# Mamba scan in a fused kernel: states summed by a tree on VectorE, B and C spread by two broadcast transfers, and 80 instead of 56 value tiles projected in layer 0

## The chip, the core and the metric

One core of a Trainium2 chip runs the whole model in one launch. Its engines are TensorE (PE, matrix products; weight loads are listed as PEld), VectorE (DVE), ScalarE (ACT), GpSimd (POOL) and SyncE (SP), each with a queue of its own that it works off in order; they meet at semaphores only. Transfers are issued from SP, ScalarE and GpSimd. The metric is the time of one execution on the device in microseconds, as the median of several runs.

## The reference, cut to what matters

The model has two layers for 128 latent rows of width 512: a windowed cross attention, an attention with a Mamba block behind it and a ternary FFN in layer 0; a cross attention over a context of 12,544 rows, a latent attention and a mixture of experts in layer 1. The change touches the Mamba block and the key and value projections of layer 1. The Mamba block (B, L = 1, 128; 1024 channels; 16 states):

```python
delta = softplus(dt @ dt_proj_w.T + dt_proj_b)
A = -jnp.exp(A_log)
def step(hst, inp):
    u_tk, d_tk, B_tk, C_tk = inp
    dA = jnp.exp(d_tk[:, :, None] * A)
    dBu = (d_tk * u_tk)[:, :, None] * B_tk[:, None, :]
    hst = hst * dA + dBu
    y = jnp.einsum('bds,bs->bd', hst, C_tk)     # sum over 16 states
    return (hst, y)
y = ys + uc * D
y = y * silu(z)
mamba_out = y @ out_proj_w.T
```

The cross attention of layer 1, which doesn't depend on the latent rows for its keys and values:

```python
q = qdq(x) @ qdq(wq).T + bq
kv = cond @ wkv.T + bkv        # cond: the 12,544 context rows, 98 tiles of 128
k, v = split(kv)
attn = softmax(einsum(q, k) * scale); o = einsum(attn, v)
```

## The kernel before

Each engine's program is written out by hand, in the order in which it is to run. `PE_STEPS`, `ACT_STEPS` and `DVE_STEPS` name the steps of three engines; a step raises its engine's semaphore, and others wait for it by name (`dve.wait_ge(*pe_s["ys7"])`). `link` and `step` on VectorE also make that engine wait for its own instruction.

**Fills.** The values of context tiles 0 to 55 (`FILLED` = 56) are projected already during layer 0, in whatever TensorE's program has free. `fill(n)` puts n passes there. A tile is 12 passes of 128x128 by 128x512 (4 slices of the contraction, 3 products each: high by high, high by low, low by high parts of numbers rounded to fp32r). Around a tile i stand: a load of 256 KB (`fill_load`, from ScalarE for i < 25 and from SP behind that), the high part by a copy on ScalarE (`fill_high`), the low part by a subtraction on GpSimd (`low_part`, L527), the passes on TensorE (L627), the copy out of PSUM on ScalarE (`fill_take`, which also makes the high part of tile i + 3), and a store of 256 KB into `v_spill`. There are three buffers for each of these. `fill_takes(n)` in ScalarE's program takes all tiles up to n before anything that stands behind it.

**Scan.** After the projections u2, z2, dt2, bc2 and dl2, TensorE spreads the 16 rows of B over 128 partitions (L827: 16 products of a broadcast identity column with the rows, into banks 0 to 3) and the 16 rows of C (L832, banks 4 to 7). VectorE and ScalarE copy B to SBUF; C stays in PSUM. ScalarE computes the decays dA of a chunk of 128 channels in two halves of 8 (`decay`, L1297), with fills taken in between. VectorE then has for each of 8 chunks a product with B (L1657), a memset (L1659), the scan over 16 x 128 elements (L1660) and a product with C (L1661). TensorE adds the 16 states of a chunk by 16 products with the identity (L843), which accumulate in PSUM, followed by 30 fill passes. VectorE reads the sums from PSUM (L1664), and the output product follows (step y2, L604).

**Layer 1.** The context is worked off in 25 blocks of 512 keys. TensorE projects the keys of a block in 4 quanta of 12 passes (L886), and for blocks from `FILLED_BLOCKS` = 14 on also the values in 4 quanta (L896), alternating; one unit of scores (L910, 12 products on four row groups) of the block before stands behind each key quantum. VectorE reduces a unit to maxima (L1730), and the next unit waits for that. Keys and values go to HBM and come back later.

Of the kernel before, what the change touches and what calls it, by code (L numbers as in the profile page):

```python
# [21 lines left out]
ALU = mybir.AluOpType  # L22
# [27 lines left out]
FILLED = 56  # L50
# [15 lines left out]
             u=26112, sz=22016, uc=23040, dl=24064, ud=25088, Bb=26112, dA=34432, dB=(28288, 8192, 5632))  # L66
# [25 lines left out]
class Steps:  # L92
# [26 lines left out]
    "P1 wr0 wr1 z2 cs2 wt0 Bb2 y_exp2 eA2 wr2 dA0 dA1 dA2 dA3 dA4 dA5 dA6 dA7 wt1 wt2",  # L119
# [14 lines left out]
def build(nc, A, out):  # L134
    with ExitStack() as st:
# [78 lines left out]
        k_spill = nc.dram_tensor("k_spill", (BLOCKS, P, 4, KB), F32).ap()  # L214
        v_spill = nc.dram_tensor("v_spill", (BLOCKS, P, 4, D), F32).ap()
# [9 lines left out]
        gathered2 = sem("gathered2")  # L225
        loads = {n: sem("ld_" + n) for n in (
# [47 lines left out]
        def fill_bank(i):  # L274
            if i < 7:
                return (7, 7, 7, 4, 5, 6, 7)[i]
            if i < FILL_ON_SP:
                return 7 - i % 2
            if i >= FILLED - 2:
                return 5 + i % 2  # L280
            return (2, 3, 1)[(i - FILL_ON_SP) % 3] if i < 41 else 2 + i % 2
# [31 lines left out]
        def _(sp):  # L313
# [47 lines left out]
            sp.wait_ge(*pe_s["z2"])  # L361
            load_parts(w["out"], 4096, "outp", "l0a_o")
# [4 lines left out]
            for i in range(FILL_ON_SP, FILLED):  # L367
# [211 lines left out]
        def _(pe):  # L579
# [184 lines left out]
            project(4, qkv, hT, D, KC, n0=2 * D).then_inc(*pe_s.done("v1"))  # L764

# [42 lines left out]
            fill(36)  # L808
# [15 lines left out]
            bcT = xn[0:32, 0:P]  # L824

            for s in range(NS):
                m = mm(bank4(0, s), ident[0:32, s:s + 1].broadcast_to([32, P]), bcT, start=True, stop=True)  # L827
            m.then_inc(*pe_s.done("B2"))
            pe.wait_ge(*dve_s["dlin2"])
            pe.wait_ge(fill_copied, FILL_ON_SP)  # L830
            for s in range(NS):
                m = mm(bank4(4, s), ident[0:32, NS + s:NS + s + 1].broadcast_to([32, P]), bcT, start=True, stop=True)  # L832
            m.then_inc(*pe_s.done("C2"))
            pe.wait_ge(*act_s["Bb2"])
            fill(180)

            for c in range(DC):
                pe.wait_ge(*dve_s[f"hc{c}"])
                if c == 4:
                    pe.wait_ge(fill_copied, 41)  # L840
                hc = R(t["dB"][c % 3], NS, P)
                for s in range(NS):
                    m = mm(pk[:, c // 4, (c % 4) * P:(c % 4 + 1) * P], ident, hc[:, s, :],  # L843
                           start=(s == 0), stop=(s == NS - 1))
                m.then_inc(*pe_s.done(f"ys{c}"))
                fill(30 if c < DC - 1 else 18)
# [115 lines left out]
            scores(0, 0)  # L962
            scores(0, 1)
            for b in range(1, BLOCKS):
                pe.wait_ge(ctx_split, b + 1)
                tail = 0
                for what, c, g in quanta(b)[2 if b == 1 else 0:]:
                    if b == BLOCKS - 1 and what == "v" and tail < 4:
                        scores(b, tail)
                        tail += 1  # L970
                    quantum(what, c, g)
                    if what == "k":
                        scores(b - 1, g)
# [201 lines left out]
        def _(act):  # L1175
# [104 lines left out]
            two("B2", t["Bb"], 0).then_inc(*act_s.done("Bb2"))  # L1280
# [21 lines left out]
            for c in range(DC):  # L1302
# [123 lines left out]
        def _(dve):  # L1426
# [208 lines left out]
            two("B2", t["Bb"], 0, key="Bb2")  # L1635
# [14 lines left out]
            dve.wait_ge(*act_s["Bb2"])  # L1650
            dve.wait_ge(*pe_s["C2"])
            for c in range(DC):
                dA, hs = R(t["dA"] + (c % 2) * 2048, NS, P), R(t["dB"][c % 3], NS, P)
                dAf, hsf = R(t["dA"] + (c % 2) * 2048, NS * P), R(t["dB"][c % 3], NS * P)
                if c >= 3:
                    dve.wait_ge(*pe_s[f"ys{c - 3}"])
# [4 lines left out]
                step(V.tensor_tensor(hs, banks(4, 16), hs, ALU.mult), f"hc{c}")  # L1661
            dve.wait_ge(*pe_s["ys7"])
            for c in range(DC):
                m = V.scalar_tensor_tensor(out=ud[:, c, :], in0=uc[:, c, :], scalar=cols[:, 60 + c:61 + c],  # L1664
                                           in1=pk[:, c // 4, (c % 4) * P:(c % 4 + 1) * P], op0=ALU.mult, op1=ALU.add)
# [361 lines left out]
```

## Time and profile before

| | |
|---|---|
| median of 3 runs | 1346.66 us (1340.99 to 1351.55) |
| profiled execution: its time, its span | 1342.85 us, 1341.0 us |
| TensorE busy | 1243.9 us (93%), weight loads 946.5 us |
| VectorE busy | 757.0 us (56%) |
| ScalarE busy | 572.2 us (43%) |
| GpSimd busy | 373.1 us (28%) |
| chain that ended last | TensorE 72%, VectorE 14%, issue 6% |
| mean granted clock of TensorE | 0.976 of full speed |

Times in rows are microseconds from the start of the span. A row of the timeline gives start, duration, engine, line and operation, what is written and read, and in brackets how long the engine was idle before and what ended that. Consecutive instructions of a line are merged into one row (x count). Matmuls overlap, so a single one's duration is longer than its share of the time. The granted clock is given as a share of 2.4 GHz.

### The profile page before, as it was taken

How to read it: one execution, taken by the hardware profiler on the slowest of the kernel's cores; microseconds unless marked ns; L12 is line 12 of the kernel's file. 1: busy time of each engine (PE TensorE's matmuls, PEld its weight loads, DVE VectorE, ACT ScalarE, POOL GpSimd, SP SyncE). 2: the span in 40 equal slices, each digit the busy share in tenths (PEclk: the TensorE clock that was granted, in tenths of full speed). 3: DMA queues.
4: the chain of work that ended last, by engine and by line, in shares of the span. 5: the costliest groups of instructions: out<-in, count | busy, mean ns of one | idle time of the engine just before them, and what ended most of it. 6: DMA issues, size and time to landing. Idle time of an engine off the chain costs nothing.

```text
span 1341.0 us, 28119 instructions
## 1 busy us (share of the span) xinstructions
PE 1243.9 (93%) x12607; PEld 946.5 (71%) x12607; DVE 757.0 (56%) x581; ACT 572.2 (43%) x808; POOL 373.1 (28%) x215
## 2 busy tenths in 40 slices
PE   6999999999999999999999999888999999697875
PEld 6876798787776666677777777677878878484511
DVE  2534779897445776553333333547998989433311
ACT  0230554774334444443334333245877878102100
POOL 5320316464434666654333433300000000000000
PEclk9999989999999999999999999899999999799999
DMA  9497445444233333432233223177776655175897
GB/s 354 168 344 317 166 134 152 138 127 150 102 119 126 126 126 142 151 147 95 95 141 142 94 99 137 48 298 289 288 260 245 218 204 182 66 312 186 333 409 306
DMA packets 56614, 252.67 MB, mean 188 GB/s; under 512 B 6752, under 2 KB 8416, under 8 KB 37936
## 3 DMA queue, kind: packets, MB, share of 16 engines
q1 hardware_dynamic: 49440, 236.93, 47.5%
q10 hardware_dynamic: 6048, 11.01, 2.5%
q0 software_dynamic: 1008, 2.95, 0.6%
q8 instruction: 99, 1.62, 0.5%
q14 instruction: 19, 0.16, 0.0%
HBM read 199.23 MB, written 51.64 MB: 187 GB/s over the span
## 4 chain that ended last, share of the span: by engine, by line
PE 72%; DVE 14%; issue 6%; DMA 3%; SPq 3%; ACT 1%; POOL 0%; DVEq 0%; POOLq 0%; ACTq 0%
PE pk L886 19%; PE pk L627 10%; PE pk L896 9%; PE pk L910 6%; DVE big L1753 6%; PE pk L939 5%; PE pk L927 5%; PE pk L604 4%; PE pk L596 3%; DVE big L1730 2%; PE pk L843 2%; PE pk L922 2%; SPq L451 2%; DMA big<-in_moe 1%; PE pk L583 1%
## 5 line engine op out<-in xcount | busy, mean ns | idle before, releaser
L1730 DVE TENSOR_REDUCE big<-pk 128x4 f32<-128x2048 f32 (+1 forms) x100 | 224.9, 2249 | 248.9 <-PE pk L910 248.8
L1753 DVE TENSOR_TENSOR big<-big 128x2048 f32<-128x2048 f32 x97 | 222.3, 2292 | 30.7 <-ACT big L1359 15.2
L1177 ACT ACTIVATE big<-pk 128x512 f32<-128x512 f32 (+4 forms) x137 | 81.9, 610 | 357.1 <-PE pk L627 132.5
L1340 ACT ACTIVATE big<-pk,cols 128x512 f32<-128x512 f32 (+1 forms) x100 | 68.1, 681 | 200.6 <-PE pk L886 200.6
L527 POOL TENSOR_TENSOR fill_l<-big,fill_h 128x512 fp32r<-128x512 f32 x56 | 105.0, 1879 | 153.4 <-ACT fill_h L1177 153.4
L557 POOL TENSOR_TENSOR key_l<-big,key_h 128x512 fp32r<-128x512 f32 (+1 forms) x100 | 125.2, 1273 | 76.0 <-ACT key_h L1177 76.0
L1359 ACT ACTIVATE big<-pk 128x1536 f32<-128x1536 f32 (+2 forms) x98 | 123.8, 1263 | 0.0
L510 POOL TENSOR_TENSOR rstd<-var,mhalf 128x1 f32<-128x1 f32 x9 | 5.0, 551 | 426.5 <-DVE var L1771 305.7
L939 PE MATMUL pk<-big 128*32 128x128 f32 x3136 | 110.2, 278 | 9.6 <-issue 8.2
L927 PEld LDWEIGHTS pk<-big 32*128 32x128 f32 x3136 | 108.5, 188 | 10.3 <-issue 6.4
L927 PE MATMUL pk<-big 32*128 32x128 f32 x3136 | 109.9, 273 | 5.0 <-issue 4.7
L939 PEld LDWEIGHTS pk<-big 128*32 128x32 f32 x3136 | 81.6, 110 | 24.1 <-issue 11.4
L627 PE MATMUL pk<-wv_h,fill_h 128*128 128x512 f32 x224 | 91.0, 406 | 0.0
L627 PE MATMUL pk<-wv_h,fill_l 128*128 128x512 f32 x224 | 89.4, 399 | 0.0
L627 PE MATMUL pk<-wv_l,fill_h 128*128 128x512 f32 x224 | 88.6, 396 | 0.0
L565 POOL TENSOR_TENSOR ctx_l_a<-big,ctx_h_a 128x2048 fp32r<-128x2048 f32 (+1 forms) x13 | 57.5, 4424 | 109.6 <-ACT ctx_h_a L1330 109.6
L1357 ACT ACTIVATE big<-pk 128x512 f32<-128x512 f32 x98 | 58.7, 599 | 61.9 <-PE pk L927 51.9
L886 PE MATMUL pk<-ctx_h_a,wk_h 128*128 128x512 f32 (+1 forms) x208 | 82.7, 397 | 0.0
L886 PE MATMUL pk<-ctx_l_a,wk_h 128*128 128x512 f32 (+1 forms) x208 | 79.4, 382 | 0.0
L886 PE MATMUL pk<-ctx_h_a,wk_l 128*128 128x512 f32 (+1 forms) x208 | 79.4, 382 | 0.0
L886 PE MATMUL pk<-ctx_h_b,wk_h 128*128 128x512 f32 x192 | 78.9, 411 | 0.0
L565 POOL TENSOR_TENSOR ctx_l_b<-big,ctx_h_b 128x2048 fp32r<-128x2048 f32 x12 | 55.1, 4589 | 83.8 <-ACT ctx_h_b L1330 83.8
(325 smaller groups left out, 2290.8 us busy)
## 6 DMA issues: line engine op xcount, KB each, us to landing
big<-in_moe SPq DMA_DIRECT2D x96, 512.0 KB, 13.9
big<-in_ctxT SPq DMA_DIRECT2D x24, 1024.0 KB, 6.9
k_spill<-big SPq DMA_DIRECT2D x24, 1024.0 KB, 4.8
big<-k_spill SPq DMA_DIRECT2D x24, 1024.0 KB, 5.0
big<-v_spill SPq DMA_DIRECT2D x24, 1024.0 KB, 5.4
v_spill<-big SPq DMA_DIRECT2D x10, 1024.0 KB, 4.8
v_spill<-big SPq DMA_DIRECT2D x36, 256.0 KB, 3.4
big<-in_ctxT SPq DMA_DIRECT2D x34, 256.0 KB, 3.1
```

The costliest lines, as they stand in the source:

```text
L527: nc.gpsimd.tensor_tensor(fill_l[i % 3][:, :, :], fill_raw[i % 3], fill_h[i % 3][:, :, :].bitcast(F32), ALU.subtract).then_inc(fill_split, 1)
L557: nc.gpsimd.tensor_tensor(key_l[b % 2][:, g, 0:n], k_new[b % 2][:, g, 0:n], key_h[b % 2][:, g, 0:n].bitcast(F32), ALU.subtract).then_inc(k ...
L565: nc.gpsimd.tensor_tensor(ctx_l[b % 2][:, 0:nt], ctx_raw[b % 2][:, 0:nt], ctx_h[b % 2][:, 0:nt].bitcast(F32), ALU.subtract).then_inc(ctx_s ...
L627: m = mm(pk[:, fill_bank(i), :], x[i % 3][:, k // 3, :], a[:, k // 3, :], start=(k == 0), stop=(k == 3 * KC - 1), skip_group_check=True)
L886: m = mm(pk[:, 4 + i % 4, 0:n], a[:, c, gs], x[b % 2][:, 0:nt, c, :], start=(c == 0 and j == 0), stop=(c == KC - 1 and j == 2))
L896: m = mm(pk[:, 4 + i % 4, :], x[b % 2][:, kt, c, :], a[:, c, :], start=(c == 0 and j == 0), stop=(c == KC - 1 and j == 2))
L927: m = mm(pk[:, (4 * T + j) % 7, g * P:(g + 1) * P], k_old[b % 2][r, g, kt * P:(kt + 1) * P], qT[r, g, :], start=False, stop=(g == 3), skip ...
L939: m = mm(pk[32 * j:32 * j + 32, 7, g * P:(g + 1) * P], v_old[b % 2][:, kt, 32 * h:32 * h + 32], p_T[T % 2][:, j, g * P:(g + 1) * P], start ...
L1177: return nc.scalar.activation(dst, src, ACT.Copy)
L1359: m = nc.scalar.activation(p_T[T % 2][:, 1:1 + n, :], pk[:, b1:b1 + n, :], ACT.Exp, scale=scale)
L1730: V.tensor_reduce(peak[:, b, 4 * g:4 * g + 4], pk[:, 0:4, 0:KEYS[b]], AX, ALU.max).then_inc(max_done, 1)
L1753: V.tensor_tensor(p_sum, p_sum, p_T[T % 2], ALU.add).then_inc(added, 1)
```

## The change

The state sums leave TensorE: VectorE multiplies the scanned states with C and adds halves three times and once more (1024, 512, 256 and 128 elements), all in SBUF, into `dl`. The spreads of B and C become transfers: SP writes the 32 rows of `bcT` to a DRAM tensor and reads it back twice with a broadcast over 128 partitions, 1 MB each, into `Bb` and `Cb`; VectorE waits for both before its first product of the loop. SP does this between the step z2 and the loads of the output weights, and its later fill loads stand behind. `FILLED` becomes 80: blocks 14 to 19 of layer 1 have only keys. Between dl2 and y2 TensorE has 696 fill passes in one piece (before 180, then 7 times 30 and 18 between the sums), and 22 passes of other places stand earlier. ScalarE takes five tiles a chunk. The scores of layer 1 run one unit later, one unit at the start instead of two.

```diff
-FILLED = 56
+FILLED = 80
+        bc_rows = nc.dram_tensor("bc_rows", (2, NS * P), F32).ap()
-            return (2, 3, 1)[(i - FILL_ON_SP) % 3] if i < 41 else 2 + i % 2
+            return (2, 3, 1)[(i - FILL_ON_SP) % 3]
             sp.wait_ge(*pe_s["z2"])
+            sp.wait_ge(*dve_s["dtbc2"])
+            sp.dma_start(bc_rows.rearrange("a (s t) -> (a s) t", s=NS), xn[0:32, 0:P]).then_inc(bc_out, 16)
+            sp.wait_ge(bc_out, 16)
+            sp.wait_ge(*pe_s["dl2"])
+            sp.dma_start(R(L0A_T["Bb"], NS * P), bc_rows[0:1, :].broadcast_to([P, NS * P])).then_inc(bc_spread, 16)
+            sp.dma_start(R(L0A_T["Cb"], NS * P), bc_rows[1:2, :].broadcast_to([P, NS * P])).then_inc(bc_spread, 16)
             load_parts(w["out"], 4096, "outp", "l0a_o")
                 if i == FILLED - 5:
-                    sp.wait_ge(*dve_s["hc7"])
-                    sp.wait_ge(*pe_s["ys7"])
+                    sp.wait_ge(*dve_s["ys7"])
...
-                        if i == FILL_ON_SP + 2:
-                            pe.wait_ge(*dve_s["Bb2"])
+                        if i == FILL_ON_SP:
+                            pe.wait_ge(*act_s["z2"])
             project(4, qkv, hT, D, KC, n0=2 * D).then_inc(*pe_s.done("v1"))
+            fill(10)
             project(3, R(w["ao"], KC, D), R(t["cT"], KC, P), D, KC).then_inc(*pe_s.done("ao1"))
+            fill(12)
             weight_mean(1)
-            fill(30)
+            fill(18)
             project_T(2, inp, xT, 8, KC, m0=8).then_inc(*pe_s.done("z2"))
-            fill(36)
+            fill(26)
             project_T(4, R(w["dt"], 1, DI), R(t["Bb"], 1, P), 8, 1).then_inc(*pe_s.done("dl2"))
-            (spreads of B and C, fill(180), and for each chunk: wait for hc, 16 products with ident, fill(30))
+            fill(696)
...
-            two("B2", t["Bb"], 0).then_inc(*act_s.done("Bb2"))
                 decay(c, 0)
-                if c < 2:
-                    fill_takes(31 + 2 * c)
+                fill_takes(30 + 5 * c + 2)
                 decay(c, 1).then_inc(*act_s.done(f"dA{c}"))
-                fill_takes((32, 34, 36, 39, 41, 44, 46, 49)[c])
+                fill_takes(30 + 5 * c + 4)
...
-            dve.wait_ge(*act_s["Bb2"])
-            dve.wait_ge(*pe_s["C2"])
+            dve.wait_ge(bc_spread, 32)
             for c in range(DC):
                 link(V.tensor_tensor(hs, bc(ud[:, c, :].unsqueeze(1), P, NS, P), Bb, ALU.mult))
                 dve.wait_ge(*act_s[f"dA{c}"])
                 link(V.memset(dA[:, :, 0:1], 0.0))
                 step(V.tensor_tensor_scan(hsf, dAf, hsf, 0.0, ALU.mult, ALU.add), f"sc{c}")
-                step(V.tensor_tensor(hs, banks(4, 16), hs, ALU.mult), f"hc{c}")
-            dve.wait_ge(*pe_s["ys7"])
+                link(V.tensor_tensor(hs, Cb, hs, ALU.mult))
+                for n in (8, 4, 2):
+                    link(V.tensor_tensor(hs[:, 0:n, :], hs[:, 0:n, :], hs[:, n:2 * n, :], ALU.add))
+                step(V.tensor_tensor(dl[:, c, :], hs[:, 0, :], hs[:, 1, :], ALU.add), f"ys{c}")
...
-            scores(0, 0)
-            scores(0, 1)
+            next_scores()          # one unit; then one behind each key quantum, and
                                    # ahead of each value quantum of the last block
```

## Rows read from the trace of the kernel before

**Rows 1.** Chain that ended last, scan stage: start, us, what.

```profile
313.49 6.82 PE pk L627 x30
320.31 3.57 PE pk L843 x32
...
327.98 6.88 PE pk L604 x16
```

**Rows 2.** Chain that ended last, blocks 13 and 14 of layer 1.

```profile
596.10 2.95 PE pk L886 x12
599.96 2.95 PE pk L896 x12
...
606.53 2.95 PE pk L896 x12
```

**Rows 3.** Windows: length, busy us of PE, PEld, DVE, ACT, POOL, clock, DMA.

```profile
500.00:599.00 99.00, 99.00 (x616) 68.86 (x615) 60.12 (x27) 44.19 (x57) 64.00 (x34) 1.00 0.38 137
599.00:836.00 237.00, 237.00 (x1305) 177.85 (x1308) 82.51 (x36) 85.69 (x118) 88.33 (x47) 1.00 0.31 117
...
398.00:403.00 5.00, 5.00 (x24) 3.67 (x23) 2.29 (x1) 0.00 (x0) 5.00 (x2) 0.66 0.00 0
```

**Rows 4.** Timeline of VectorE from the softplus to the end of the loop.

```profile
208.46 13.73 DVE L1643 SCALAR_TENSOR_TENSOR big<-big 128x1024 f32<-128x1024 f32 x7
222.22 1.22 DVE L1644 SCALAR_TENSOR_TENSOR big<-big 128x1024 f32<-128x1024 f32 x1
...
228.67 3.26 DVE L1657 TENSOR_TENSOR big<-big 128x2048 f32<-128x2048 f32 x1
238.88 0.07 DVE L1659 MEMSET big<- 128x16 f32 x1 [6.95 <-ACT big L1297]
238.99 4.42 DVE L1660 TENSOR_TENSOR_SCAN big<-big 128x2048 f32<-128x2048 f32 x1
...
279.54 5.23 DVE L1660 TENSOR_TENSOR_SCAN big<-big 128x2048 f32<-128x2048 f32 x1
284.81 2.29 DVE L1661 TENSOR_TENSOR big<-pk,big 128x2048 f32<-128x2048 f32 x1
...
324.00 2.15 DVE L1664 SCALAR_TENSOR_TENSOR big<-big,cols,pk 128x128 f32<-128x128 f32 x8 [6.06 <-PE pk L843]
```

**Rows 5.** Timeline of GpSimd, softplus and loop.

```profile
208.66 2.18 POOL L527 TENSOR_TENSOR fill_l<-big,fill_h 128x512 fp32r<-128x512 f32 x1 [0.79 <-ACT fill_h L1177]
...
219.53 1.57 POOL L527 TENSOR_TENSOR fill_l<-big,fill_h 128x512 fp32r<-128x512 f32 x1 [0.67 <-ACT fill_h L1177]
...
284.94 1.28 POOL L527 TENSOR_TENSOR fill_l<-big,fill_h 128x512 fp32r<-128x512 f32 x1 [4.45 <-ACT fill_h L1177]
...
287.66 8.26 POOL L527 TENSOR_TENSOR fill_l<-big,fill_h 128x512 fp32r<-128x512 f32 x2 [1.44 <-ACT fill_h L1177]
```

**Rows 6.** Timeline of TensorE: weight mean, spreads of B and C, second score unit.

```profile
150.58 0.38 PE L768 MATMUL pk<-sc,ones 128*128 128x1 f32 x2 [1.90 <-DVE sc L1554]
...
189.55 3.83 PE L827 MATMUL pk<-xn,cst 32*128 32x128 f32 x32
193.22 5.94 PE L832 MATMUL pk<-xn,cst 32*128 32x128 f32 x32
...
397.84 0.51 PE L910 MATMUL pk<-key_h,q_h 32*128 32x512 f32 x4 [2.56 <-DVE big L1730]
```

**Rows 7.** Timeline of ScalarE ahead of and in the first decay.

```profile
193.42 1.02 ACT L1177 ACTIVATE big<-pk 128x1024 f32<-128x1024 f32 x1 [4.20 <-PE pk L827]
...
197.39 5.08 ACT L1257 ACTIVATE big<-big,sc 128x5632 f32<-128x5632 f32 x1
...
231.94 0.60 ACT L1177 ACTIVATE big<-pk 128x512 f32<-128x512 f32 x1 [1.60 <-PE pk L627]
...
232.96 2.44 ACT L1297 ACTIVATE big<-big,cols 128x128 f32<-128x128 f32 x8
```

**Rows 8.** DMA issues: KB each, us from issue to landing.

```profile
big<-in_rows SPq DMA_DIRECT2D x1, 1024.0 KB, 5.6
```

More of the change, by code:

```diff
@@ L65 @@
 L0A_T = dict(hT=21504, qkT=22016, v=23040, p=23552, pT=24576, cT=25600, ao=21504,
-             u=26112, sz=22016, uc=23040, dl=24064, ud=25088, Bb=26112, dA=34432, dB=(28288, 8192, 5632))
+             u=26112, sz=22016, uc=23040, dl=24064, ud=25088, Bb=26112, dA=34432, dB=28288, Cb=8192)
 FFN_W = dict(w1=10240, w2=15872, w3=0)
@@ L118 @@
     "qn0 qa0 g1 g3 g5 g7 kb P0 PT0 oc oh0",
-    "P1 wr0 wr1 z2 cs2 wt0 Bb2 y_exp2 eA2 wr2 dA0 dA1 dA2 dA3 dA4 dA5 dA6 dA7 wt1 wt2",
+    "P1 wr0 wr1 z2 cs2 wt0 y_exp2 eA2 wr2 dA0 dA1 dA2 dA3 dA4 dA5 dA6 dA7 wt1 wt2",
     "e3",
@@ L225, in build @@
         gathered2 = sem("gathered2")
+        bc_out = sem("state_rows_out")
+        bc_spread = sem("state_rows_spread")
         loads = {n: sem("ld_" + n) for n in (
@@ L823, in _ @@
             project_T(4, R(w["dt"], 1, DI), R(t["Bb"], 1, P), 8, 1).then_inc(*pe_s.done("dl2"))
[L824 to L846, printed above, removed]
+            fill(696)
             pe.wait_ge(*dve_s["y2"])
@@ L961, in _, with next_scores @@
             quantum(*quanta(1)[1])
-            scores(0, 0)
-            scores(0, 1)
+            units = iter(range(4 * BLOCKS))
+            def next_scores():
+                for u in units:
+                    scores(u // 4, u % 4)
+                    break
+            next_scores()
             for b in range(1, BLOCKS):
                 pe.wait_ge(ctx_split, b + 1)
-                tail = 0
                 for what, c, g in quanta(b)[2 if b == 1 else 0:]:
-                    if b == BLOCKS - 1 and what == "v" and tail < 4:
-                        scores(b, tail)
-                        tail += 1
+                    if b == BLOCKS - 1 and what == "v":
+                        next_scores()
                     quantum(what, c, g)
                     if what == "k":
-                        scores(b - 1, g)
+                        next_scores()
+            assert not list(units)
             pe.wait_ge(max_done, 4 * BLOCKS)
@@ L1634, in _ @@
             step(V.scalar_tensor_tensor(out=na, in0=dlf, scalar=-1.0, in1=dlf, op0=ALU.mult, op1=ALU.min), "sp2")
-            two("B2", t["Bb"], 0, key="Bb2")
             dve.wait_ge(*act_s["y_exp2"])
@@ L1649, in _ @@
             Bb = R(t["Bb"], NS, P)
-            dve.wait_ge(*act_s["Bb2"])
-            dve.wait_ge(*pe_s["C2"])
+            Cb = R(t["Cb"], NS, P)
+            dve.wait_ge(bc_spread, 32)
             for c in range(DC):
[L1653 to L1656, printed above, removed]
+                dA, hs = R(t["dA"] + (c % 2) * 2048, NS, P), R(t["dB"], NS, P)
+                dAf, hsf = R(t["dA"] + (c % 2) * 2048, NS * P), R(t["dB"], NS * P)
                 link(V.tensor_tensor(hs, bc(ud[:, c, :].unsqueeze(1), P, NS, P), Bb, ALU.mult))
@@ L1660, in _ @@
                 step(V.tensor_tensor_scan(hsf, dAf, hsf, 0.0, ALU.mult, ALU.add), f"sc{c}")
-                step(V.tensor_tensor(hs, banks(4, 16), hs, ALU.mult), f"hc{c}")
-            dve.wait_ge(*pe_s["ys7"])
+                link(V.tensor_tensor(hs, Cb, hs, ALU.mult))
+                for n in (8, 4, 2):
+                    link(V.tensor_tensor(hs[:, 0:n, :], hs[:, 0:n, :], hs[:, n:2 * n, :], ALU.add))
+                step(V.tensor_tensor(dl[:, c, :], hs[:, 0, :], hs[:, 1, :], ALU.add), f"ys{c}")
             for c in range(DC):
                 m = V.scalar_tensor_tensor(out=ud[:, c, :], in0=uc[:, c, :], scalar=cols[:, 60 + c:61 + c],
-                                           in1=pk[:, c // 4, (c % 4) * P:(c % 4 + 1) * P], op0=ALU.mult, op1=ALU.add)
+                                           in1=dl[:, c, :], op0=ALU.mult, op1=ALU.add)
             step(m, "y2s")
```

4 rows, old and new, of tables (DVE_STEPS, PE_STEPS) are left out of this document.

## The prediction

> **What bounds the kernel now.** I read the chain of waits first. In the scan stage (the Mamba block of layer 0) it lies on TensorE without a gap: 32 records of state sum for a channel chunk (16 fp32 products with the identity, two passes each, 3.57 us), then 30 fill passes (6.82 us), and again [rows 1]; a chunk takes 10.39 us, and the output product L604 starts at 327.98. A fill pass is 6.82 / 30 = 0.227 us, so a value tile of 12 passes is 2.73 us. In layer 1 the same chain shows a key quantum with its scores every 3.85 us as long as a block has only keys (596.10 to 599.96), and a key and a value quantum every 6.57 us later (599.96 to 606.53) [rows 2]: a value tile costs 2.72 us there. The windows show TensorE busy for all of 99.00 and all of 237.00 us of the two stretches [rows 3]. So TensorE sets the time in both places, and the reader should see that a tile costs the same in either: moving one buys nothing by itself. What it can buy is cover for a stage in which another engine is last.
>
> Then VectorE beside GpSimd in the scan stage. VectorE is only just not last there: it waited 6.06 us at the end of the loop [rows 4], its operations otherwise follow each other closely. And their durations are not constant. The scan took 4.42 us once and 5.23 us otherwise; the first product with B 3.26 us, against 2.29 us for the product with C that reads PSUM [rows 4]. The long ones are those beside which GpSimd computes the low part of a fill tile; two of GpSimd's low parts took 8.26 us with a scan in the middle, while the one at 284.94, beside the product with C from PSUM, took 1.28, and that product 2.29: those two don't disturb each other [rows 4, 5]. The seven steps of L1643 (two SBUF inputs, 1.22 us alone, as the next line L1644 shows) took 13.73 us together instead of 8.54, with five low parts beside them, of which the first and the last are shown [rows 4, 5]: 5.19 / 5 = 1.04 us each. The two engines take turns.
>
> **Part 1: what TensorE loses.** The spreads of B and C (3.83, then 5.94 us with its slow second half, 9.6 us from start to end) [rows 6] and eight state sums of 3.57 = 28.6 us. 24 value tiles leave blocks 14 to 19 of layer 1: 24 x 2.72 = 65.3 us off, TensorE being full there and in blocks of keys alone. With the scores running one unit behind, the one stall of 2.56 us between the first two score units goes [rows 6], and with it the stretch behind it at clock 0.66, between the levels of 1.2 and 2.4 GHz [rows 3]; in 5 us that is 1.7 us of work. Later score waits stay as they are: at the last block the same number of units is worked off.
>
> **Part 2: when the scan can start.** The three groups of fill passes ahead of their old places fill idle time such as the 1.90 us before the second weight mean [rows 6], but VectorE's chain from the layer norm to the convolution, in the same order as before, comes next: 0 to 4 us, taken as 1. The fills begin at 189.55 - 1.0 = 188.6 where the spread of B began. Tiles 20 to 22 are ready and end at 196.8. Tile 23 needs its high part from ScalarE, which stands behind the ternary round of w3 (5.08 us from 197.39) [rows 7]. ScalarE's copy of B waited for the spread and ended at 194.4 [rows 7]; without it the softplus's exponential can follow VectorE's step at 192.2 directly, so the round comes some 2.2 us earlier, and the 1.0 us: it ends at 199.3. Copy, high part and low part add 3.2, so TensorE idles from 196.8 to 202.5. After such an idle I charge 1.8 us of half clock (the stretch in [rows 3], behind an idle of 2.56 us, lost 1.7). Tiles 23 to 30 then end at 202.5 + 1.8 + 8 x 2.73 = 226.1, against 231.94 when ScalarE took tile 30 before [rows 7]. ScalarE now takes tiles 31 and 32, not 31 alone, between the halves of the first decay, which costs 2.0. The first scan starts at 238.99 - 5.7 + 2.0 = 235.3. ScalarE, and not the B and C rows, was what it waited for (6.95 us) [rows 4].
>
> The two broadcasts: a write of 16 KB, its landing, and two reads of 1 MB each, queued on SP ahead of the output weights (2 MB) and fill load 25. The existing broadcast of 1 MB landed in 5.6 us [rows 8]. Both are ordered at about 189 and land by about 202, with the weights by 205; VectorE's first product, which reads B, stood at 228.67 [rows 4] and comes some 3 us earlier, before the scan that waits for ScalarE until 235.3. So the rows have over 20 us of cover, and only what exceeds it would count. Fill load 25 has to be there by 204 for ScalarE; a microsecond or two can be lost there, which the idle of TensorE before y2 would hide, unless the first take slips.
>
> **Part 3: VectorE's loop.** Per chunk: product 2.29, gap 0.08, memset 0.07, gap 0.03, scan 4.42, gap 0.04, product with C 2.29 (as long from SBUF as from PSUM without company), gap 0.04: 9.26 us. The tree adds 1024, 512, 256 and 128 elements: the first takes 1.22 like L1644, and from 2.29 for 2048 and 1.22 for 1024 elements [rows 4] (1.07 per 1024 and 0.15 fixed) the others are 0.69, 0.42 and 0.28: 2.61, with four gaps 2.77. Together 12.03, say 12.05; eight less the first product are 94.0 us. What I expect to decide: the C product now has two SBUF inputs, like all of the tree, so there is no operation left in the loop beside which GpSimd runs freely. From tile 36 to 79, 44 low parts have to be taken in turn while the loop runs. The bounds of one are nothing (if the short operations let GpSimd in for free) and its own 1.28 us, the length of the one at 284.94 [rows 5]. The rows give 1.04 between SBUF operations with short gaps and 0.81 before a scan; at four of the first and one of the second a chunk, 1.00. So 44 us. The loop ends at 235.3 + 94.0 + 44.0 = 373.3; the last steps (2.15 and 1.22 us) [rows 4] bring the output product to 376.7: 48.7 us later than 327.98. TensorE would have done its 696 passes before: the gates are decay(c), which waits for scan c - 2, and the takes behind it. The sixth scan ends at about 331; from there 10 tiles to 77 need 36 us with the delays of their low parts: 367. About 10 us of idle stand before the output product, after which the clock costs 2 us more (bounds 0 and 4).
>
> The SBUF page of the Trainium skill ("SBUF — State Buffer", Who interferes with whom) says that a VectorE instruction with two SBUF inputs contends with a GpSimd instruction that reads SBUF, and that the second one to issue fully blocks until the first finishes. The trace agrees in kind (5.23 against 4.42 us). If every low part cost its full 1.28 us, the sum would be 12 us dearer, 1340 for the median. This rule speaks against the change.
>
> Moved waits: SP stops at fill 75 for ys7 (some 13 us, before 4) with the spills of tiles 76 and 77 and the layer-1 weights behind it; tile 79 is the first to need one of these spills, and the weights keep their place to the output product. From there on all follows as before. ScalarE's work in the loop (two half decays of 2.44 us [rows 7] and five takes of 1.1 to 1.2) is 10.8 us against 17.
>
> **Sum.** +48.7 + 2.0 - 65.3 - 2.6 - 1.7 = -18.9 us. The profiled execution took 1342.85 us (span 1341.0): 1324. The median of the three runs is 3.8 above it; I forecast **1328** for it. The measurement cannot tell less than about 1% (13.5 us).
>
> **Rivals.** (a) TensorE stays last: the tree fits between low parts, because GpSimd gets through in gaps at little cost. VectorE would be done at 332.7 and TensorE ends its fills at 202.5 + 1.8 + 55 x 2.73 = 354.5: +26.5, without the second clock loss: 26.5 - 69.6 = -43, **1303**. For it speaks that most of the tree is short; against it the 1.04 us. Chance 0.16.
> (b) GpSimd loses the turn: with gaps of 0.04 us and no PSUM operation VectorE could take the port again each time. GpSimd then works only in the gap before the scan and while VectorE waits for the decay, which stands behind five tiles. A chunk is 12.05 + 1.04 + 4 x 2.73 = 24.0 us, the loop ends at 425, the output product starts at 428: 100 + 2 - 69.6 = +33, **1379**. The point from which the kernel is slower than before is 1.00 + 18.9 / 44 = 1.43 us a low part. Against it: five low parts got in among the seven steps of L1643, with the same gaps. Chance 0.10.
> (c) The front end is late: tile 23 or fill load 25 comes several us later, or TensorE runs at half clock longer after both idles. 8 to 12 us dearer: **1338**. Nothing in the trace excludes it; chance 0.16.
> My forecast has the rest, 0.58.
>
> **Numbers.** Around the forecast the price of a low part (0.8 to 1.28) gives -9 to +12 us, so of its 0.58 some 0.41 lies below -13.5. With (a) and a little of (c): faster 0.60; same 0.26; slower 0.14, which is (b) and the far end of (c). The range reaches from (a) at 1303 to the forecast with 1.28 us and a late front end, 1350; left out are (b) and half of what lies beyond (a).
>
> **What would show it.** Output product at about 377; the product with C at a mean over 2.6 us and a loop period near 17 us; TensorE idle before the output product about 10 us; GpSimd's low parts at a mean above 2 us in the loop; blocks 14 to 19 of layer 1 at 15.4 us each. If the C product stays at 2.29 and the period is 13.65 us, (a) is right; if VectorE waits for the decay in every chunk, (b). The forecast fails if the low parts' price is wrong by 0.4 us, or if the key blocks alone don't keep TensorE full.

## The result, and the profile after

The changed kernel takes **1327.55 us** (median of 4 runs, 1324.09 to 1330.74); the kernel before took 1344.66 beside it (4 runs, 1340.99 to 1351.55). The ratio is 0.9856, with a 95% interval of 0.9818 to 0.9894: 1.4% faster. The forecast was 1328. The profiled run of the changed kernel is the highest of its four, 1330.74 us with a span of 1328.6, and that of before lies below its own median, so the two spans differ by 12.4 us and the medians by 17.

The page of the changed kernel, busy time of each engine and the shares of the chain that ended last:

```profile
PE 1213.0 (91%) x12287; PEld 909.0 (68%) x12287; DVE 810.4 (61%) x612; ACT 582.9 (44%) x831; POOL 432.2 (33%) x239
...
PE 65%; DVE 22%; issue 7%; DMA 3%; SPq 1%; ACT 1%; POOL 0%; DVEq 0%; POOLq 0%; ACTq 0%
```

VectorE now holds 22% of the chain, some 290 us, and its scan loop is part of it. The timeline of VectorE, one chunk in the middle of the loop and the end (start, duration, idle time before in brackets); its rows answer to [rows 4]:

```profile
308.03 5.24 DVE L1648 TENSOR_TENSOR_SCAN big<-big 128x2048 f32<-128x2048 f32 x1
313.31 3.19 DVE L1649 TENSOR_TENSOR big<-big 128x2048 f32<-128x2048 f32 x1
316.54 5.34 DVE L1651 TENSOR_TENSOR big<-big 128x1024 f32<-128x1024 f32 x3
321.91 0.29 DVE L1652 TENSOR_TENSOR big<-big 128x128 f32<-128x128 f32 x1
322.24 3.26 DVE L1645 TENSOR_TENSOR big<-big 128x2048 f32<-128x2048 f32 x1
325.58 0.07 DVE L1647 MEMSET big<- 128x16 f32 x1
325.69 5.25 DVE L1648 TENSOR_TENSOR_SCAN big<-big 128x2048 f32<-128x2048 f32 x1
...
375.40 1.22 DVE L1657 TENSOR_TENSOR big<-big 128x1024 f32<-128x1024 f32 x1
```

A chunk takes 325.69 - 308.03 = 17.66 us, with no wait in it. The product with C (L1649), 2.29 us from PSUM before, is 3.19; the first three additions of the tree (L1651) take 5.34 in place of the 2.33 that I had worked out for them alone. GpSimd's timeline beside that chunk, to be laid against [rows 5]:

```profile
309.75 11.84 POOL L535 TENSOR_TENSOR fill_l<-big,fill_h 128x512 fp32r<-128x512 f32 x4 [0.76 <-ACT fill_h L1170]
321.96 1.38 POOL L535 TENSOR_TENSOR fill_l<-big,fill_h 128x512 fp32r<-128x512 f32 x1 [0.37 <-ACT fill_h L1170]
324.68 1.97 POOL L535 TENSOR_TENSOR fill_l<-big,fill_h 128x512 fp32r<-128x512 f32 x1 [1.34 <-ACT fill_h L1170]
```

Six low parts stand beside one chunk; four of them need 11.84 us, the scan among them, where one alone needs 1.28 [rows 5]. Then TensorE, timeline and waits (in all, times, longest) up to the output product:

```profile
376.68 8.58 PE L612 MATMUL pk<-big 128*128 128x512 f32 x16 [9.79 <-DVE big L1657]
```

```profile
PE pk L612 <- DVE big L1657: 9.8, 1, 9.8
PE pk L635 <- POOL fill_l L535: 9.2, 15, 3.5
```

The product begins at 376.68 us where it began at 327.98 [rows 1]. TensorE stood idle for 9.79 us before it, and the product then took 8.58 us; where TensorE is not idle before it, the same instruction has 7.03 (a run below). The granted clock was 0.56 in the first 3.3 us of the product and 0.83 over its whole length: half clock again, 1.2 GHz of 2.4 for a part of it.

Landmarks worked out from the timelines (first instruction of each stage, us):

| | before | after | difference |
|---|---|---|---|
| output product of layer 0 | 328.0 | 376.7 | +48.7 |
| first key projection, layer 1 | 373.4 | 423.8 | +50.4 |
| turned scores (projection done) | 890.4 | 869.5 | -20.9 |
| denominators (values summed) | 1148.2 | 1135.3 | -12.9 |
| span | 1341.0 | 1328.6 | -12.4 |

So layer 0 gives away 50.4 us, the projection of layer 1 wins 71.3 (517.0 to 445.7), and the values stage, which the change doesn't touch, is 8.0 us longer (257.8 to 265.8). The last one was in no step of the forecast.

### The profile page after: what moved, and what is told of

It is laid out like the page before. It is cut to its first block, busy times and chain, and to the rows that moved or that the text cites. A ratio compares the mean times of both kernels' runs of the same rounds, so it can differ in the third digit from the quotient of the medians.

```text
span 1328.6 us, 27629 instructions
## 1 busy us (share of the span) xinstructions
PE 1213.0 (91%) x12287; PEld 909.0 (68%) x12287; DVE 810.4 (61%) x612; ACT 582.9 (44%) x831; POOL 432.2 (33%) x239
## 4 chain that ended last, share of the span: by engine, by line
PE 65%; DVE 22%; issue 7%; DMA 3%; SPq 1%; ACT 1%; POOL 0%; DVEq 0%; POOLq 0%; ACTq 0%
PE pk L874 19%; PE pk L898 7%; PE pk L927 6%; PE pk L915 6%; PE pk L635 5%; PE pk L884 4%; PE pk L612 4%; DVE big L1648 3%; DVE big L1651 3%; PE pk L604 3%; PE pk L910 3%; DVE big L1743 2%; DVE big L1720 2%; DVE big L1649 2%; DVE big L1645 2%
## 5 line engine op out<-in xcount | busy, mean ns | idle before, releaser
L1170 ACT ACTIVATE big<-pk 128x512 f32<-128x512 f32 (+5 forms) x136 | 80.8, 605 | 297.9 <-PE pk L635 127.3
L535 POOL TENSOR_TENSOR fill_l<-big,fill_h 128x512 fp32r<-128x512 f32 x80 | 164.9, 2076 | 133.1 <-ACT fill_h L1170 133.1
L635 PE MATMUL pk<-wv_h,fill_h 128*128 128x512 f32 x320 | 128.8, 402 | 10.1 <-POOL fill_l L535 10.1
L635 PE MATMUL pk<-wv_h,fill_l 128*128 128x512 f32 x320 | 126.5, 395 | 0.0
L635 PE MATMUL pk<-wv_l,fill_h 128*128 128x512 f32 x320 | 126.5, 395 | 0.0
L635 PEld LDWEIGHTS pk<-wv_h,fill_h 128*128 128x128 f32 x320 | 60.4, 189 | 30.4 <-POOL fill_l L535 16.8
```

Of the source, the lines that this page charges most:

```text
L535: nc.gpsimd.tensor_tensor(fill_l[i % 3][:, :, :], fill_raw[i % 3], fill_h[i % 3][:, :, :].bitcast(F32), ALU.subtract).then_inc(fill_split, 1)
L635: m = mm(pk[:, fill_bank(i), :], x[i % 3][:, k // 3, :], a[:, k // 3, :], start=(k == 0), stop=(k == 3 * KC - 1), skip_group_check=True)
L1170: return nc.scalar.activation(dst, src, ACT.Copy)
```

## The experiments

Twelve kernels, grouped by the question they answer. Each time stands beside runs of the kernel before on the same chip, and so does its ratio.

### Low parts cut to eight columns

The loop without its companion: of the last 44 low parts only 8 of 128 columns of each of the four input groups are computed, so the values of 44 tiles lack most of that correction.

```
-  nc.gpsimd.tensor_tensor(fill_l[i % 3][:, :, :], ...
+  n = 8 if i >= 36 else P
+  nc.gpsimd.tensor_tensor(fill_l[i % 3][:, :, 0:n], ...
```

> The changed kernel, but GpSimd computes only 8 of 128 columns of each slice of the low part for tiles 36 to 79 (the rest of these low parts is stale, so the values of 44 tiles lack that correction). Theory 1, GpSimd and VectorE take turns at SBUF and each low part costs the loop 0.93 us: the loop period falls from 17.65 us to 12.1 to 13.7 (the tiles on TensorE then set it), the output product comes some 20 us earlier, TensorE no longer idles ahead of it, and the kernel takes about 1307 us. Theory 2, the tree itself and the order on ScalarE (takes ahead of decays) set the period: it stays above 16 us, and the time within 5 us of the changed kernel's 1327.

Measured: 1311.84 us, ratio 0.9757 [0.9708, 0.9807]. Timeline of VectorE, one chunk:

```profile
277.81 4.43 DVE L1649 TENSOR_TENSOR_SCAN big<-big 128x2048 f32<-128x2048 f32 x1
282.27 2.37 DVE L1650 TENSOR_TENSOR big<-big 128x2048 f32<-128x2048 f32 x1
284.67 2.44 DVE L1652 TENSOR_TENSOR big<-big 128x1024 f32<-128x1024 f32 x3
287.14 0.29 DVE L1653 TENSOR_TENSOR big<-big 128x128 f32<-128x128 f32 x1
287.47 2.29 DVE L1646 TENSOR_TENSOR big<-big 128x2048 f32<-128x2048 f32 x1
291.71 0.07 DVE L1648 MEMSET big<- 128x16 f32 x1 [1.95 <-ACT big L1290]
```

The own work of a chunk is 291.81 - 277.81 - 1.95 = 12.05 us, the figure of the forecast, and what is left is a wait of 1.95 us for ScalarE's decay, which doesn't cost anything here: VectorE is done at 347 us, and the output product starts at 357.60, at the end of TensorE's fills without idle time. The only edit is to GpSimd's low parts, so it is they that lengthen VectorE's work in a chunk from 12.05 to 17.66 us. The product came 19.1 us earlier, as expected (20); the time is 4.8 us above the 1307 expected, since the values stage took 266.6 us.

Even these short instructions wait for a scan. Beside the scan from 305.86 to 310.28 us GpSimd's 32 columns took 3.64 us (from 306.68); at 300.62, where they fell between two additions, they took 0.25.

### C spread by TensorE, read from PSUM

The second broadcast is dropped; sixteen products spread C into PSUM as before, and the product with C reads them there.

```
-  sp.dma_start(R(L0A_T["Cb"], NS * P), bc_rows[1:2, :]...)
+  for s in range(NS):
+      m = mm(bank4(4, s), ident[0:32, NS + s:NS + s + 1].broadcast_to([32, P]), bcT, ...)
-  link(V.tensor_tensor(hs, Cb, hs, ALU.mult))
+  link(V.tensor_tensor(hs, banks(4, 16), hs, ALU.mult))
```

> The changed kernel, but C is spread by the 16 products into PSUM again, behind fill tile 22 where TensorE waits anyway, and VectorE's product with C reads PSUM. Theory 1: one low part a chunk, a little more with luck, passes beside that product free of charge, the period falls from 17.65 to about 16.5 us, the output product comes 7 to 10 us earlier, about 1319 us. Theory 2: the length of VectorE's work counts and not its inputs: no change in the period, the time the same or up to 6 us longer for the products.

Measured: 1327.4 us, ratio 0.9862 [0.9821, 0.9903]: no different. Yet the loop changed as it should. The product with C is back at 2.29 us, a chunk took 16.63 us (316.35 to 332.98; 16.5 was expected), VectorE's last step ended at 365.9 in place of 376.6, and the idle time before the output product is gone:

```profile
374.38 7.03 PE L611 MATMUL pk<-big 128*128 128x512 f32 x16
```

It starts all the same at 374.38, since TensorE's own fills end only there. The waits of the stretch from the first scan:

```profile
ACT big L1176 <- PE pk L634: 53.3, 27, 4.8
POOL fill_l L534 <- ACT fill_h L1176: 45.9, 24, 3.4
DVE big L1654 <- ACT big L1295: 22.1, 8, 4.4
...
PE pk L634 <- POOL fill_l L534: 12.3, 8, 2.7
```

The three engines of a fill wait for each other in a ring, TensorE for GpSimd's low part, ScalarE for TensorE, GpSimd for ScalarE, and the ring lengthens with each low part that starts behind a scan. TensorE's fills had ended at 366.9 in the changed kernel; here they end 7.5 us later. In the loop TensorE waits 12.3 us for low parts in place of 5.7, and its granted clock is 0.96 in place of 1.00. The 16 products that spread C are not the cause: they took 3.83 us at 199.75, in the place of 3.54 us for which TensorE of the changed kernel stands idle. So at most 10 us were to be had from a faster VectorE, and the ring took them.

### The tree with 56 tiles

```
-FILLED = 80
+FILLED = 56
-            fill(696)
+            fill(408)
```

> The changed kernel with 56 value tiles in layer 0 as before (408 fill passes between dl2 and y2, ScalarE's takes as before). Theory 1, the tree pays only by the tiles whose projection covers it: 20 low parts instead of 44 stand beside the loop, so it ends about 22 us earlier, but 24 x 2.72 = 65 us of value quanta are back in layer 1: about 43 us slower than the changed kernel, 1370 us, slower than before by 25 us. Theory 2, taking the sums off TensorE is what pays by itself: about as fast as before or faster, at most 1345 us.

Measured: 1366.64 us, ratio 1.0156 [1.0116, 1.0196]: the tree and the broadcasts alone make the kernel slower by 1.6% (1370 and 25 us slower were expected). The waits of TensorE up to the output product show why:

```profile
PE pk L635 <- POOL fill_l L535: 39.6, 14, 11.3
PE pk L612 <- DVE big L1658: 15.3, 1, 15.3
```

TensorE stands for 55 us and has nothing to do. So the 24 tiles are not an extra of this change: without them there is no gain. This pair also gives the two prices of the forecast once more. The projection of layer 1 takes 511.0 us here and 445.7 in the changed kernel, 65.3 us for 24 tiles; and VectorE's loop, from 233.37 to 346.36 us with no wait in it, has 21 low parts beside it: (112.99 - 94.0) / 21 = 0.90 us each.

### 80 tiles with the old state sums, twice

The kernel before with 80 tiles, the fills put behind the state sums. In the first, ScalarE takes tiles between the decays as the changed kernel does; in the second the decays come ahead of the takes.

```
-FILLED = 56
+FILLED = 80
-                fill(30 if c < DC - 1 else 18)
+                fill(67 if c < DC - 1 else 47)
-                fill_takes((32, 34, 36, 39, 41, 44, 46, 49)[c])
+                fill_takes((31, 32, 34, 37, 43, 48, 54, 60)[c])   (the second; none between the halves)
```

> The kernel before with 80 value tiles and nothing else: spreads and state sums stay on TensorE, 67 fill passes behind each sum instead of 30 (47 behind the last instead of 18), ScalarE takes five tiles a chunk. Theory 1, a tile costs 2.73 us in layer 0 and 2.72 us in layer 1 and TensorE is full in both: the same time as before within 5 us, about 1345 us. Theory 2, the tiles bring the gain wherever they come from: about 1327 us, like the changed kernel.

> The kernel before with 80 tiles and its old scan sums on TensorE, as in the run of 80 tiles alone, but with ScalarE's decays ahead of more takes (takes to tile 31, 32, 34, 37, 43, 48, 54, 60 behind the decays of chunks 0 to 7, none between the halves). Theory 1 (the 15 us that 80 tiles alone lost came from my order of takes and decays, which let scans wait for decays and TensorE for scans): no wait of TensorE for a scan's product, and the time is back at the kernel before, 1345 to 1350, so the tree is what brings the gain. Theory 2 (they came from GpSimd, which has 24 more low parts to make beside VectorE's loop and is last there): TensorE waits for low parts instead and the time stays near 1360.

Measured: 1362.78 us, ratio 1.0125 [1.0085, 1.0165], and 1357.61, ratio 1.0093 [1.0064, 1.0122]. I had expected no change of the first and missed by 15 us. Its waits of TensorE, then those of the second:

```profile
PE pk L843 <- DVE big L1660: 9.2, 3, 5.1
PE pk L627 <- POOL fill_l L527: 5.7, 5, 1.1
```

```profile
PE pk L627 <- POOL fill_l L527: 6.7, 4, 3.5
PE pk L627 <- ACT big L1177: 1.8, 3, 0.9
```

The waits for VectorE's product go with my order of the decays: the second kernel has none. Most of the loss stays: the output product starts at 406.09, 78.1 us later than before, where 24 tiles are 65.3 us of passes. Of the 12.8 us beyond the passes, 5.5 are waits: 8.5 us for the fills' helpers, against 3.0 us of waiting in the loop before. Some 3 us are clock (0.83 and 0.91 in the two stretches of 20 us from 240, where the kernel before has 0.91 and 1.00). The rest, some 4 us, stays open. So these 24 tiles were not free for a TensorE that is last: GpSimd's low parts came late in the scan loop. With two PSUM banks for the fills from tile 41 on, as before, and not the changed kernel's three, this kernel is not quite the changed one without its tree; TensorE's waits for ScalarE's copies, 1.8 us in all, are the most that this shows as. The projection of layer 1 took 451.6 us here, 65.4 less than the 517.0 of before.

With the run before, this answers what brings the gain: the tree without the tiles is slower than the kernel before, the tiles without the tree are slower too, and only both together are faster.

### 88 tiles

```
-FILLED = 80
+FILLED = 88
-            fill(696)
+            fill(792)
```

> The changed kernel with the values of 88 key tiles in layer 0 instead of 80 (96 fill products more before the output product). Theory 1 (VectorE is last by 9.8 us in the changed kernel, and a tile more costs its loop only the read of one low part beside it, about 0.93 us): VectorE's part grows by 8 x 0.93 = 7.4 us, TensorE's by 8 x 2.72 = 21.8 less the 9.8 us that it stood idle = 12.0, so TensorE becomes last at the output product by some 4 us, the product starts near 389, and layer 1 loses 21.8 us: about 10 us less than the changed kernel, near 1318. Theory 2 (GpSimd sets the loop: it makes low parts at the pace that it gets beside VectorE, 2.08 us each and none during scans): the 8 further tiles come at GpSimd's pace behind the loop's end, TensorE stands idle for them, and the time moves by less than 4 us.

Measured: 1319.58 us (1317.36 to 1324.96), ratio 0.9794 [0.9751, 0.9838]; two kernels beside it on the same chip that differ from the changed one by little (the next two) took 1327.29 and 1330.21. VectorE and TensorE around the output product:

```profile
376.85 1.23 DVE L1657 TENSOR_TENSOR big<-big 128x1024 f32<-128x1024 f32 x1
```

```profile
388.01 7.03 PE L612 MATMUL pk<-big 128*128 128x512 f32 x16
```

The order has turned: VectorE is done at 378, TensorE goes on until 388.01 and is never idle before the product, which is at full clock. Expected were 389 and 1318. So the idle time of the changed kernel was room for tiles, and eight fill it.

### The output weights behind the fill fetches

```
-            load_parts(w["out"], 4096, "outp", "l0a_o")
             for i in range(FILL_ON_SP, FILLED):
                 ...
+                if i in (32, 34):
+                    o = (i - 32) * 1024
+                    sp.dma_start(R(L0A_W["out"] + o, 2048), A["outp"][:, o:o + 2048])...
```

> The changed kernel with the 2 MB of output weights issued in the fill loop (behind tiles 32 and 34's turns) instead of right behind the two broadcasts. Theory 1 (the fetch of fill tile 25 was late because 2 MB of output weights were put ahead of it, ScalarE waited 3.9 us for it, and with it the decays and the first scan): the wait falls below 1.5 us, the idle time of TensorE near 202 us from 3.5 to about 1 us, the first scan starts 2 to 3 us earlier, and the time falls by 2 to 3 us to about 1325. Theory 2 (the two broadcasts alone hold the DMA engines until the fetch lands): wait and time stay within 1 us.

Measured: 1327.29 us, ratio 0.9838 [0.9797, 0.9879]: no gain over the changed kernel's 0.9856 that could be measured. In the changed kernel ScalarE waits for the fetch of tile 25, behind 4 MB of broadcasts and weights:

```profile
209.43 0.64 ACT L1170 ACTIVATE fill_h<-big 128x512 fp32r<-128x512 f32 x1 [3.90 <-DMA big<-in_ctxT]
```

That wait is gone in this kernel, but TensorE's idle time is not:

```profile
203.09 0.50 PE L637 MATMUL pk<-wv_h,fill_h 128*128 128x512 f32 x1 [3.57 <-POOL fill_l L537]
```

and the first scan starts at 235.95, as in the next kernel, where the wait stands. I had blamed the wrong one of two delays. TensorE's is ScalarE's 5.09 us rounding, which the forecast had named.

### Score units in their old place

```
             next_scores()
+            next_scores()
             for b in range(1, BLOCKS):
```

> The changed kernel with the score units of layer 1 in the old place (two units ahead of block 1, so that no unit lags). Theory 1 (the values stage of the changed kernel is 8 us longer than before because the first fetches of keys and values wait for the last score unit, which now comes one value projection later: the stretch from turned scores to the denominators is 257.8 and 258.9 us in two kernels with the old order, 261.4 to 266.6 in four with the new): that stretch falls to 258 to 261 us, the wait for the keys' fetch from 3.2 to about 1 us, and the time by 3 to 7 us to 1321 to 1325. Theory 2 (the order was changed because ScalarE or VectorE hold up TensorE in the projection with the old one at this number of tiles): the projection stage gets longer by as much, and the time stays within 1%.

Measured: 1330.21 us, ratio 0.9859 [0.9821, 0.9898]. Waits of TensorE from 860 us on, in the changed kernel and in this one (without the issue rows):

```profile
PE pk L910 <- DMA big<-k_spill: 3.2, 1, 3.2
PE pk L910 <- ACT big L1170: 1.6, 1, 1.6
```

```profile
PE pk L910 <- ACT big L1171: 1.6, 1, 1.6
```

The wait for the fetched keys goes with the old order, as expected, and the values stage falls from 265.8 to 261.6 us. But the projection grows from 445.7 to 450.4, with TensorE waiting 11.4 us for VectorE's maxima in place of 7.9 (10 times in place of 9). The new order of the scores wins 4.7 us in one stage and gives back 4.2 in the next. Of the 8.0 us by which the values stage is longer it explains about half; the rest, 3.8 us, stays open. It is idle time under "issue" and half clock, and this stage was between 257.8 and 271.0 us in all the kernels here.

### Half of each low part made twice

```
+  if i >= 36:
+      nc.gpsimd.tensor_tensor(fill_l[i % 3][:, :, 0:64], ...).then_inc(half_low, 1)
+      pool.wait_ge(half_low, i - 35)
   nc.gpsimd.tensor_tensor(fill_l[i % 3][:, :, :], ...
```

> The changed kernel in which GpSimd makes, for the last 44 fill tiles, half of each low part once more (a subtraction of 256 columns ahead of the whole one, same result). GpSimd's work in the scan loop grows by half. Theory 1 (VectorE loses to a low part in proportion to its length, 0.93 us for 1.28 us of work): the loop gets 44 x 0.47 = 20 us longer and the time rises to about 1348. Theory 2 (VectorE loses a fixed turn for each GpSimd instruction, whatever its length): 44 x 0.93 = 41 us longer, about 1368. Theory 3 (VectorE loses nothing more, GpSimd uses gaps): within 1% of the changed kernel.

Measured: 1364.31 us, ratio 1.011 [1.0063, 1.0156]. The number is near that of the second theory, and the theory is wrong all the same. VectorE beside GpSimd, one chunk:

```profile
315.59 0.07 DVE L1652 MEMSET big<- 128x16 f32 x1 [4.22 <-ACT big L1294]
315.69 4.42 DVE L1653 TENSOR_TENSOR_SCAN big<-big 128x2048 f32<-128x2048 f32 x1
320.15 2.63 DVE L1654 TENSOR_TENSOR big<-big 128x2048 f32<-128x2048 f32 x1
```

```profile
314.11 1.30 POOL L540 TENSOR_TENSOR fill_l<-big,fill_h 128x512 fp32r<-128x512 f32 x1
316.52 4.12 POOL L537 TENSOR_TENSOR fill_l<-big,fill_h 128x256 fp32r<-128x256 f32 x1 [1.11 <-ACT fill_h L1175]
320.71 3.19 POOL L540 TENSOR_TENSOR fill_l<-big,fill_h 128x512 fp32r<-128x512 f32 x1
```

A chunk is 20.4 us, of which VectorE waits 4.2 for the decay and works 16.2, less than the 17.66 of the changed kernel. VectorE is done at 395.6, TensorE's fills at 408.6, where the output product starts. The loser is the fill ring: half a low part, 0.74 us where VectorE was idle, began 0.8 us after the scan, took 4.12 us and ended 0.5 us behind it, and TensorE waited for low parts for 36.5 us from 190 us to the output product. This is what rival (b) of the prediction described, with GpSimd last and VectorE waiting for the decay in every chunk; 0.74 us more of GpSimd's work a tile is enough to bring it about. How the price of a low part goes with its length this run can't say, since it changed which engine is last.

### 88 tiles, ScalarE's takes first; then the weights later too; then 92 tiles

The first takes tiles 20 to 23 ahead of ScalarE's 5.09 us rounding; the second also has the output weights behind the fetches; the third is the second with 92 tiles.

```
+            fill_takes(23)
             ternary_round(2, "w3")
             fill_takes(30)
```

> The kernel with 88 tiles, in which ScalarE takes fill tiles 20 to 23 before the 5.09 us rounding of the third feed-forward weight instead of behind it. Theory 1 (with 88 tiles TensorE is last up to the output product, so its 3.57 us of idle time near 203 us and the twelve products at half clock behind it count in full; both come from the takes that stand behind ScalarE's 5.09 us instruction, since the idle time stayed when the fetch of tile 25 was early): TensorE's idle time near 203 us falls below 1 us, the output product starts some 4 us earlier, and the time falls by 4 to 5 us to about 1315. Theory 2 (what TensorE gains there it loses again waiting for low parts, which GpSimd makes at its pace beside VectorE): the idle time only moves into the scan loop and the time stays within 1.5 us of 1319.6.

> 88 tiles with both delays near 200 us taken away at once: ScalarE takes fill tiles 20 to 23 before the 5.09 us rounding, and the output weights are issued in the fill loop. Theory 1 (the two stand one behind the other: with the takes first, the fetch behind 4 MB of DMAs is late by 7.39 us and TensorE stands for 5.66; with the weights later alone, ScalarE's 5.09 us stay): TensorE's idle time near 203 to 213 us falls below 1.5 us, the output product starts about 4 us ahead of its 386 us in the kernel with 88 tiles, and the time is 4 us below 1319.6, near 1315. Theory 2 (the saved time comes back as waits for low parts in the scan loop): within 1.5 us of 1319.6.

> The same with 92 tiles. With TensorE last on both sides, a tile more costs layer 0 its 2.72 us and spares layer 1 2.72 us. Theory 1: the same time as with 88 tiles, within 2 us. Theory 2 (GpSimd's pace in the scan loop or a half clock behind it makes the further tiles dearer in layer 0): 3 us or more above it. Theory 3 (VectorE is still last with 88 tiles, since TensorE was sped up): up to 4 us below it.

Measured: 1324.83 us (1318.6 to 1329.65), ratio 0.9827 [0.9792, 0.9863]; 1322.0 (1314.17 to 1325.77), ratio 0.9789 [0.9748, 0.9831]; 1319.38 (1315.86 to 1321.51), ratio 0.9781 [0.9754, 0.9807]. None is measurably better than 88 tiles alone, where 1315, 1315 and a time within 2 us of the second were expected. The first has its output product at 396.3 us, 8.3 later than with 88 tiles alone, where 4 earlier was expected; its first scan comes at 241.13, 5.6 us later. Of that up to 2.9 us are half clock at 88 us, ahead of the edit (6.70 us in place of 3.84 for the same 32 products). With the takes first, ScalarE and then TensorE met the fetch that is queued behind 4 MB:

```profile
210.49 0.63 ACT L1170 ACTIVATE fill_h<-big 128x512 fp32r<-128x512 f32 x1 [7.39 <-DMA big<-in_ctxT]
```

```profile
213.56 0.79 PE L635 MATMUL pk<-wv_h,fill_h 128*128 128x512 f32 x1 [5.66 <-POOL fill_l L535]
```

With both delays taken away the idle time near 200 us fell to one wait of 1.97 us and the first scan came at 232.61, 3 us earlier than with 88 tiles alone. The output product came at 387.60, 0.4 earlier: TensorE waited 10.6 us for low parts in all, as before (10.5), only later, in the scan loop. That run also started 0.2 us later and had a half clock at 88 us that the other had not (5.23 in place of 3.84 us for the same 32 products), so the edits brought 0.4 us as measured and about 2 us with these two differences taken off; the values stage of its profiled run was 5 us longer at a clock of 0.96, which is the spread of this kernel. With 92 tiles the output product comes at 397.42, 9.8 us later, and the projection of layer 1 is 424.0 - 413.2 = 10.8 us shorter: even, as expected once TensorE is last on both sides.

## Why the prediction was right

**Part 1, what TensorE loses: right.** 24 x 2.72 = 65.3 us was 65.3 between the tree with 56 and with 80 tiles, and 65.4 in the kernel with 80 tiles and old sums. The stall at the score units, 2.6 + 1.7 = 4.3 us, was 4.7 by the run with the old order. What I had not seen is that the later last unit delays the first fetch of the keys: chunks of keys have to be read back before the values stage starts, and that gave 4.2 us back. Within what these runs can tell, the term should have been nought.

**Part 2, the start of the scan: right to a microsecond.** I wrote 235.3; two runs whose code is the same up to there (88 tiles; the old score order) had 235.57 and 235.96. The profiled run of the changed kernel itself had 238.29, because it was already late before the first changed instruction (its 32 products of L751 at 89.39 us took 5.47 us instead of 3.84). TensorE's idle time ended at 202.7 in the kernel with 88 tiles, where I had 202.5, but it was 3.5 us long and not 5.7, since the fills ahead of it were later. The rows of B and C were hidden, as I said; the 2 MB of weights behind them did make ScalarE wait 3.90 us, and this cost nothing as long as TensorE and the scan waited for something else.

**Part 3, the loop: right, and the one that mattered.** The work of its own was 12.05 us a chunk, the price of a low part 0.93 us and not 1.00: from 238.29 to 373.14 the loop took 134.85, less 94.0 of its own, over 44; the loop with 56 tiles gave 0.90. The 1.04 of the forecast was read a little high: the 13.73 us of the seven steps hold six gaps of 0.03 us too, and without them it is 1.00. With this the product came at 376.68 for a forecast 376.7, a late start and a cheaper loop having cancelled; without the late start it is 374.4 (the runs with the weights later and the old score order). The idle time was 9.8 us for 10, and the clock behind it cost 1.6 for 2. The other signs came too: a period of 17.66 us for "near 17", the product with C at 3.19 for "over 2.6", and GpSimd's 44 low parts at a mean of 2.54 for "above 2".

The rule of the Trainium skill ("SBUF — State Buffer", Who interferes with whom), that the second of two such instructions blocks until the first has finished, shows in the timelines: a low part that starts just behind the start of a scan ends only after it, 0.5 us behind the scan's end for the one of 256 columns above. The price of a whole low part for VectorE is not the full 1.28 us but 0.93, so the sum that charged 1.28, 1340, is too dear.

**The rivals.** (a), TensorE stays last at 1303, is what the kernel with short low parts did, whose output product comes at 357.6 (the rival had 354.5); it took 1311.84 and not 1303, its values stage being 8.8 us longer than before. (b), GpSimd loses the turn, took half as much work again on GpSimd. (c), a late front end, did not come about: 3 us in one run, not 8 to 12.

**The sum.** -18.9 was -12.4 between the two profiled runs: the output product as forecast, the projection of layer 1 1.7 us better (71.3 for 69.6), the values stage 8.0 us worse, and the rest 0.2 apart. Between the medians it was -17.1 (1344.66 to 1327.55). The forecast was added to a median of 1346.66 for the kernel before, which is 2.0 us lower with the fourth run, and this made up for the 1.8 us by which the gain was smaller. That the forecast hits to half a microsecond is therefore partly luck: the terms of layer 0 and of the projection are right to 2 us, and a stage that I took for untouched was off by 8 in the profiled pair.

## What to carry to other kernels

A reduction moved from the engine that is last to one that has time need not win anything by itself: here it lost 1.6%, until the freed time was filled with work taken from a later stage. So size the filler by the idle time that the profile shows, to the point where both engines end together (88 tiles, not 80: 1319.6 us). And where one helper engine reads the same memory as the loop, count its instructions in the loop and price them from rows where the two stand side by side: here the loop was VectorE's own time plus 0.93 us for each instruction of 1.28. The slack of the helper has to be looked at as well: a faster VectorE, or half as much work again on GpSimd, moved the waiting into the ring of the fills.

When two delays stand one behind the other, taking away either can show nothing: here the first scan came earlier (by 3 us) only with both gone. Even that brought no measurable time, since TensorE then waited for low parts in the loop.

## What the runs showed of the hardware that I had not expected

A GpSimd subtraction that starts within 0.9 us of the start of a scan of VectorE ends only after it, even a short one: 256 columns took 4.12 us beside a scan of 4.42, and 0.74 alone; 32 columns took 3.64 us, and 0.25 between two additions. A product with one input in PSUM does not take part in this: 2.29 us beside low parts, against 3.19 with both inputs in SBUF.

With the companion made short (32 columns in all), the same operations ran at their lone durations: 4.43 for the scan, 2.44 for the three additions, in place of 5.24 and 5.34.
